# Latent attention with single rotary queries and early keys, and 13 expert slots with the shared expert behind the first group

## The edit

Rotary queries are projected once (64 columns per head, two heads on the partitions of one tile) and multiplied by cosine and sine afterwards. The key latent is projected first, and the keys are projected while the query latent is normed and turned. The causal mask enters the scores by a matmul with the identity; scores, softmax, transposes and outputs go in two halves of eight heads. The expert ring has 13 slots instead of 10; the gate and up weights load in two parts with a semaphore each; the gathered tokens are packed at 10 columns per expert instead of 32. The shared expert's up and down projections move into the first expert group. The bias of the block before is added to the residual early.

```diff
-MOE_W = dict(su=31488, sg=44800, router=46848, eb=46976, sd=29440,
-             ring=(8192, 11264, 14336, 17408, 20480, 35584, 38656, 41728, 0, 3072))
-MOE_T = dict(xg=25344, big=33536, gw=33536, gwT=34560, sm=23552, g=23872, sgt=24032, eg=24544, hh=24800, hT=25056,
-             msk=47008, y=48096)
+L1A_W = dict(qbn=25344, qbp=31488, qa=34560, kva=36096, kbk=37120, kbv=39168, wo=0)
+L1A_T = dict(ql=23552, qlT=23936, ckv=24320, kT=24576, kpe=24960, kn=34560, mask=36608, qc=37120, qs=38144, qn=25344,
+             p=29440, v=27392, pT=25344, o=29440, rows=47872, ropes=48384, ident=48640)
+MOE_W = dict(su=39680, sg=37632, router=48384, eb=48512, sd=25344,
+             ring=(8192, 11264, 14336, 17408, 20480, 41728, 44800, 31488, 34560, 0, 3072, 28416, 38656))
...
+                cs = slice(2 * part, 2 * part + 2)
+                sp.dma_start(slot_gate_up(e)[:, cs, :], moe[e, :, 1024 * part:1024 * part + 1024].rearrange(
+                    "p (c n) -> p c n", c=2)).then_inc(gate_up_in[part][e % SLOTS], 16)
 
             def load_down(e):
                 sp.dma_start(slot_down(e), moe[e, :, GU:SLOT]).then_inc(down_in[e % SLOTS], 16)
 
+            def load_expert(e):
+                load_gate_up(e, 0)
+                load_gate_up(e, 1)
+                load_down(e)
...
             sp.wait_ge(*dve_s["x4"])
-            for e in range(5):
-                load_gate_up(e)
-                load_down(e)
-            sp.wait_ge(*pe_s["qp5"])
-            load_gate_up(5)
-            load_down(5)
+            for e in range(7):
+                load_expert(e)
+            sp.wait_ge(*pe_s["qp5b"])
+            load_expert(7)
             w = MOE_W
-            sp.wait_ge(*pe_s["kn5"])
-            for e in (6, 7):
-                load_gate_up(e)
-                load_down(e)
-            sp.wait_ge(*pe_s["S5"])
-            load(R(w["su"], 2048), "suw", "shared")
+            sp.wait_ge(*pe_s["S5b"])
+            load_expert(8)
             sp.wait_ge(*pe_s["v5"])
             load(R(w["router"], 128), "router", "router")
             sp.dma_start(R(w["eb"], NE), A["ebias"].broadcast_to([P, NE])).then_inc(L["router"], 16)
             sp.dma_start(R(MOE_T["msk"], 64), A["moec"].broadcast_to([P, 64])).then_inc(L["router"], 16)
             load(R(w["sg"], 2048), "sgw", "shared")
-            sp.wait_ge(*pe_s["PT5"])
+            load(R(w["su"], 2048), "suw", "shared")
+            sp.wait_ge(*pe_s["o5b"])
             load(R(w["sd"], 2048), "sdw", "shared_d")
             sp.wait_ge(*pe_s["y5"])
-            for e in (8, 9):
-                load_gate_up(e)
-                load_down(e)
+            for e in (9, 10, 11):
+                load_expert(e)
             for q in range(GROUPS):
                 freed = [e for e in range(PER * q + SLOTS, PER * q + SLOTS + PER) if e < NE]
                 if freed:
                     sp.wait_ge(gu_done, q + 1)
-                for e in freed:
-                    load_gate_up(e)
+                for part in range(2):
+                    for e in freed:
+                        load_gate_up(e, part)
+                if q == 0:
+                    sp.wait_ge(*pe_s["su6"])
+                    load_expert(12)
...
+            project(2, R(w["kva"], KC, 256), xT, 256, KC).then_inc(*pe_s.done("ckv5"))
             project(1, R(w["qa"], KC, 384), xT, 384, KC).then_inc(*pe_s.done("ql5"))
-            project(2, R(w["kva"], KC, 256), xT, 256, KC).then_inc(*pe_s.done("ckv5"))
+            pe.wait_ge(*dve_s["kpe5"])
+            turn(pk[:, 3, 0:P], R(t["ckv"], P))
+            for c in range(2):
+                m = turn(pk[:, 3, (1 + c) * P:(2 + c) * P], R(t["kpe"], 2, P)[:, c, :])
+            m.then_inc(*pe_s.done("kT5"))
+            pe.wait_ge(L["l1a_k"], 64)
+            pe.wait_ge(*dve_s["kT5"])
+            ckT, qlT = R(t["kT"], 3, P), R(t["qlT"], 3, P)
+            kbk = R(w["kbk"], 1, 2048)
+            project_T(4, kbk, ckT, 8, 1)
             pe.wait_ge(*dve_s["ql5"])
-            ql = R(t["ql"], 3, P)
             for c in range(3):
-                m = turn(pk[:, 3, c * P:(c + 1) * P], ql[:, c, :])
+                m = turn(pk[:, 2, c * P:(c + 1) * P], R(t["ql"], 3, P)[:, c, :])
             m.then_inc(*pe_s.done("qlT5"))
-            pe.wait_ge(*dve_s["kpe5"])
-            turn(pk[:, 4, 0:P], R(t["ckv"], P))
-            turn(pk[:, 4, P:2 * P], R(t["kpe"], P)).then_inc(*pe_s.done("kT5"))
-            pe.wait_ge(*dve_s["kT5"])
-            qlT = R(t["qlT"], 3, P)
+            project_T(6, kbk, ckT, 8, 1, m0=8).then_inc(*pe_s.done("kn5"))
+            pe.wait_ge(*dve_s["qlT5"])
             project_T(0, R(w["qbn"], 3, 2048), qlT, H, 3).then_inc(*pe_s.done("qn5"))
-            project_T(4, R(w["qbp"], 3, 2048), qlT, H, 3).then_inc(*pe_s.done("qp5"))
+            pe.wait_ge(*dve_s["kn5"])
+            wqp = R(w["qbp"], 3, 1024)
+            project_T(4, wqp, qlT, 4, 3).then_inc(*pe_s.done("qp5a"))
+            project_T(5, wqp, qlT, 4, 3, m0=4).then_inc(*pe_s.done("qp5b"))
+
+            def place(h):
+
+                return 8 * (h // 8) + 4 * (h % 2) + (h % 8) // 2
+
+            qn, kn, qc5, qs5 = R(t["qn"], H, P), R(t["kn"], H, P), R(t["qc"], 8, P), R(t["qs"], 8, P)
             pe.wait_ge(*dve_s["qn5"])
             pe.wait_ge(*act_s["qn5"])
-            ckT = R(t["kT"], 2, P)
-            pe.wait_ge(L["l1a_k"], 48)
-            project_T(0, R(w["kbk"], 1, 2048), ckT, H, 1).then_inc(*pe_s.done("kn5"))
-            pe.wait_ge(*dve_s["kn5"])
             pe.wait_ge(*act_s["kn5"])
-            qn, qp, kn = R(t["qn"], H, P), R(t["qp"], H, P), R(t["kn"], H, P)
-            for h in range(H):
-                mm(bank4(0, h), qn[:, h, :], kn[:, h, :], start=True, stop=False)
-                m = mm(bank4(0, h), qp[:, h, :], ckT[:, 1, :], start=False, stop=True)
-            m.then_inc(*pe_s.done("S5"))
+            pe.wait_ge(*dve_s["mask5"])
+            for k, half in enumerate("ab"):
+                heads = range(8 * k, 8 * k + 8)
+                for b in range(2):
+                    if k:
+                        pe.wait_ge(*dve_s["qp5b"])
+                    mm(pk[:, 2 + 2 * k + b, :], ident_r[:, :], mask_r[:, :, :], start=True, stop=False, skip_group_check=True)
+                for h in heads:
+                    mm(bank4(2, place(h)), qn[:, h, :], kn[:, h, :], start=False, stop=False, skip_group_check=True)
+                pe.wait_ge(*dve_s["qp5" + half])
+                for q_part, c in ((qc5, 1), (qs5, 2)):
+                    for h in heads:
+                        r = slice(64 * (h % 2), 64 * (h % 2) + 64)
+                        m = mm(bank4(2, place(h)), q_part[r, h // 2, :], ckT[r, c, :], start=False, stop=(c == 2),
+                               skip_group_check=True)
+                m.then_inc(*pe_s.done("S5" + half))
             for b in range(4):
-                m = mm(pk[:, 4 + b, :], ckT[:, 0, :], R(w["kbv"], 2048)[:, b * 512:(b + 1) * 512], start=True, stop=True)
+                m = mm(pk[:, (6 + b) % 8, :], ckT[:, 0, :], R(w["kbv"], 2048)[:, b * 512:(b + 1) * 512], start=True, stop=True)
             m.then_inc(*pe_s.done("v5"))
-            pe.wait_ge(*dve_s["v5"])
+            pr = R(t["p"], H, P)
+            for k, half in enumerate("ab"):
+                pe.wait_ge(*dve_s["P5" + half])
+                for i in range(8 * k, 8 * k + 8):
+                    m = turn(bank4(2, i), pr[:, i, :])
+                m.then_inc(*pe_s.done("PT5" + half))
+            v, pT = R(t["v"], H, P), R(t["pT"], H, P)
             pe.wait_ge(*act_s["v5"])
-            pr = R(t["p"], H, P)
-            for h in range(H):
-                if h % 8 == 0:
-                    pe.wait_ge(*dve_s["P5a" if h == 0 else "P5b"])
-                m = turn(bank4(4, h), pr[:, h, :])
-            m.then_inc(*pe_s.done("PT5"))
-            pe.wait_ge(*dve_s["PT5"])
-            pe.wait_ge(*act_s["PT5"])
-            v, pT = R(t["v"], H, P), R(t["kn"], H, P)
-            for h in range(H):
-                m = mm(bank4(0, h), v[:, h, :], pT[:, h, :], start=True, stop=True)
-            m.then_inc(*pe_s.done("o5"))
-            pe.wait_ge(*dve_s["o5"])
-            pe.wait_ge(*act_s["o5"])
+            pe.wait_ge(*act_s["PT5a"])
+            by_place = sorted(range(H), key=place)
+            for i, h in enumerate(by_place):
+                if i == 8:
+                    pe.wait_ge(*dve_s["PT5b"])
+                m = mm(pk[:, (6 + i // 4) % 8, (i % 4) * P:(i % 4 + 1) * P], v[:, h, :], pT[:, i, :], start=True, stop=True)
+                if i % 8 == 7:
+                    m.then_inc(*pe_s.done("o5" + "ab"[i // 8]))
+            wo, o5 = R(w["wo"], H, D), R(t["o"], H, P)
+            pe.wait_ge(*act_s["o5a"])
             pe.wait_ge(L["l1a_o"], 64)
-            project(4, R(w["wo"], H, D), R(t["qn"], H, P), D, H).then_inc(*pe_s.done("y5"))
+            for i, h in enumerate(by_place):
+                if i == 8:
+                    pe.wait_ge(*dve_s["o5b"])
```

(164 more changed lines are left out.)

33 lines of the change are left out of this document (13 added, 20 removed), and 10 rows, old and new, of tables (DVE_STEPS, PE_STEPS).

## What the kernel has to compute

```python
def _L1_attn_ref(x, ...):                  # 16 heads, nope 128, rope 64, value 128
    q = (_rmsnorm(x @ wq_a, q_a_ln_w) @ wq_b).reshape(b, s, 16, 192)
    q_nope, q_pe = q[..., :128], q[..., 128:]
    ckv = x @ wkv_a
    compressed_kv, k_pe = ckv[..., :128], ckv[..., 128:]
    kv = (_rmsnorm(compressed_kv, kv_a_ln_w) @ wkv_b).reshape(b, s, 16, 256)
    k_nope, v = kv[..., :128], kv[..., 128:]
    q_pe, k_pe = _apply_rope(q_pe), _apply_rope(k_pe)      # k_pe is shared by all heads
    scores = einsum(concat(q_nope, q_pe), concat(k_nope, k_pe)) * 192 ** -0.5
    attn = softmax(where(causal, scores, min))
    return (attn @ v).reshape(b, s, 2048) @ wo
def _moe_forward(x, ...):                  # 32 experts, 10 token places each
    topk_idx, topk_w = _router(x)
    G, U = Xp @ W_gate, Xp @ W_up          # Xp: the tokens gathered for each expert
    Y = (silu(G) * U) @ W_down
    shared = silu(x @ shared_gate.T) * (x @ shared_up.T) @ shared_down.T
    return scatter_add(Y * slots_w) + shared
```

## Baseline

| what | value |
|---|---|
| median of 3 | 1409.27 us (1408.52 to 1418.74) |
| profiled execution, its span | 1404.41 us, 1402.4 us |
| granted TensorE clock, mean | 0.96 of full |
| PE, DVE, ACT, POOL busy | 1263.4, 760.6, 574.1, 380.8 us |
| HBM read, written | 200.54 MB, 51.64 MB |
| expert weights, issue to landing, median | 16.0 us for 1024 KB, 18.0 us for 512 KB |
| last reload's wait in the chain that ended last | 23.25 us |

### Its profile

The page is one execution under the profiler, slowest core; times in us unless marked ns, Lnnn a source line. Parts: engine busy times, 40 slices in busy tenths (PEclk is TensorE's granted clock), DMA queues, the critical chain, the costliest instruction groups (busy, mean ns, idle before and its releaser), DMA issues.

```text
span 1402.4 us, 28075 instructions
## 1 busy us (share of the span) xinstructions
PE 1263.4 (90%) x12618; PEld 959.9 (68%) x12618; DVE 760.6 (54%) x573; ACT 574.1 (41%) x807; POOL 380.8 (27%) x214
## 2 busy tenths in 40 slices
PE   5999999999979999999999999879999996868765
PEld 4876798887766666677777776668878784855211
DVE  1634778996325775553333335368989895243100
ACT  0220554775224444443333333257778781012000
POOL 5320216673316665663243243000000000000000
PEclk9999989999989999999999999999999998979988
DMA  9587435434313344332422422497766551452895
GB/s 269 226 317 303 172 128 168 123 110 148 143 61 121 124 147 150 121 120 105 166 91 105 166 76 90 172 374 259 268 253 233 196 200 74 166 215 90 336 418 242
DMA packets 51654, 253.98 MB, mean 181 GB/s; under 512 B 6208, under 2 KB 7744, under 8 KB 29072
## 3 DMA queue, kind: packets, MB, share of 16 engines
q1 hardware_dynamic: 44480, 238.24, 45.9%
q10 hardware_dynamic: 6048, 11.01, 2.3%
q0 software_dynamic: 1008, 2.95, 0.6%
HBM read 200.54 MB, written 51.64 MB: 180 GB/s over the span
## 4 chain that ended last, share of the span: by engine, by line
PE 72%; DVE 11%; issue 7%; DMA 7%; SPq 1%; ACT 1%; POOL 0%; DVEq 0%; POOLq 0%
PE pk L867 18%; PE pk L614 9%; PE pk L877 9%; PE pk L891 6%; PE pk L920 5%; PE pk L908 5%; DVE big L1690 4%; PE pk L583 4%; PE pk L591 3%; DMA big<-in_moe 3%; PE pk L903 2%; PE pk L824 2%; DVE big L1669 2%; PE pk L1076 2%; DMA big<-k_spill 1%
## 5 line engine op out<-in xcount | busy, mean ns | idle before, releaser
L1669 DVE TENSOR_REDUCE big<-pk 128x4 f32<-128x2048 f32 (+1 forms) x100 | 224.9, 2249 | 248.1 <-PE pk L891 247.9
L1118 ACT ACTIVATE big<-pk 128x512 f32<-128x512 f32 (+5 forms) x136 | 80.9, 608 | 399.2 <-PE pk L614 130.8
L1690 DVE TENSOR_TENSOR big<-big 128x2048 f32<-128x2048 f32 x97 | 222.3, 2292 | 31.7 <-ACT big L1302 11.8
L1281 ACT ACTIVATE big<-pk,cols 128x512 f32<-128x512 f32 (+1 forms) x100 | 68.1, 681 | 210.2 <-PE pk L867 210.2
L515 POOL TENSOR_TENSOR fill_l<-big,fill_h 128x512 fp32r<-128x512 f32 x56 | 113.4, 2030 | 145.7 <-ACT fill_h L1118 145.7
L545 POOL TENSOR_TENSOR key_l<-big,key_h 128x512 fp32r<-128x512 f32 (+1 forms) x100 | 124.8, 1270 | 85.2 <-ACT key_h L1118 85.2
L498 POOL TENSOR_TENSOR rstd<-var,mhalf 128x1 f32<-128x1 f32 (+1 forms) x8 | 4.6, 572 | 440.6 <-DVE var L1709 305.1
L1300 ACT ACTIVATE big<-pk 128x1536 f32<-128x1536 f32 (+2 forms) x98 | 123.8, 1263 | 0.0
L920 PE MATMUL pk<-big 128*32 128x128 f32 x3136 | 109.5, 276 | 8.3 <-issue 6.8
L908 PEld LDWEIGHTS pk<-big 32*128 32x128 f32 x3136 | 107.6, 188 | 9.9 <-issue 6.2
L908 PE MATMUL pk<-big 32*128 32x128 f32 x3136 | 108.8, 272 | 4.8 <-issue 4.7
(11 more groups left out here) (317 smaller groups left out, 2335.8 us busy)
## 6 DMA issues: line engine op xcount, KB each, us to landing
big<-in_moe SPq DMA_DIRECT2D x32, 1024.0 KB, 16.0
big<-in_ctxT SPq DMA_DIRECT2D x24, 1024.0 KB, 6.9
k_spill<-big SPq DMA_DIRECT2D x24, 1024.0 KB, 4.8
big<-k_spill SPq DMA_DIRECT2D x24, 1024.0 KB, 5.0
big<-v_spill SPq DMA_DIRECT2D x24, 1024.0 KB, 5.4
big<-in_moe SPq DMA_DIRECT2D x32, 512.0 KB, 18.0
v_spill<-big SPq DMA_DIRECT2D x10, 1024.0 KB, 4.8
v_spill<-big SPq DMA_DIRECT2D x36, 256.0 KB, 3.5
```

The source lines that it names most:

```text
L1669: V.tensor_reduce(peak[:, b, 4 * g:4 * g + 4], pk[:, 0:4, 0:KEYS[b]], AX, ALU.max).then_inc(max_done, 1)
L1690: V.tensor_tensor(p_sum, p_sum, p_T[T % 2], ALU.add).then_inc(added, 1)
```

## Forecast, written ahead of the run

The prediction took the first freed slot, the bytes streamed behind it and the tail to set the end. Gains of 17 + 6 + 8 + 7 = 38 us, less 1, gave 1372 us, range 1362 to 1386.

## Timing with the edit

The edit saved 3.4% of the run time.

| | before | after |
|---|---|---|
| median, us | 1412.65 (4 runs, 1408.52 to 1418.74) | 1362.12 (4 runs, 1355.54 to 1367.84) |
| ratio, 95% interval | | 0.9662 (0.9631 to 0.9693) |
| the same kernel once more, in a second session | 1411.29 (7 runs) | 1362.85 (4 runs), ratio 0.9656 (0.9634 to 0.9678) |
| span of the profiled run, us | 1402.4 | 1358.7 |
| granted clock, mean | 0.96 | 0.979 |

The account below looks back on a forecast made before the run.

Parts of the forecast that it names:

- The main cause: Last 220 us: the first freed slot's time, the bytes behind it and the tail after the last byte set the end.
- Attention, to the first score: Rotary queries projected once save 5.5 us; early keys take 3.6 us and a 1.4 us copy wait off, query norm 2.
- Scores to residual: From 47 us to some 43: 20 more matmuls cost about 4.5 us, but softmax overlaps and copies go in halves.
- Router to first group: Shared up projection, product and 3.4 us down projection leave the path to the first expert group: some 6 us gained.
- Stream: Expert weights: 13 slots leave 20 experts behind the first group, 75 us for 83, so 8 us gained.
- Tail: After the last weights land: downs queued last and two gate/up chunks done early leave about 8 us of 15, 7 gained.
- The 1 us taken off for groups close behind the stream: Expert groups at the end: 1 us deducted from the summed gain because groups now finish close behind the stream.
- Bias add: The bias add leaves the path ahead of the attention: 0.7 us gained.

## Looking back

### Why the prediction was right, and which terms were off

The measured time was 1362.12 us, against 1412.65 us before. The prediction said 1372 us, range 1362 to 1386, and was right about direction and mechanism and short of the size. It summed 37 us of gain, from 1409 us, and 48 us were measured, so the time lies only 0.1 us inside the lower edge of the range; that it is inside at all owes something to luck. Of the 11 us that were missing, one mis-sized step in the attention gives 4 to 6, the other terms nearly cancel, and 6 to 7 us were not located. The measured sizes below are differences of the first trace of each kernel, with the spread over two traces of each where it matters.

- **The main cause was named rightly: the expert weights stream without a break from the first group's gate and up, and that stream sets the end.** The first group starts 86.0 us behind the norm ahead of the attention instead of 114.6, 28.6 us sooner, and what follows it takes 11.9 us less (103.6 to 91.7): together 40.5 us, the main part of the gain. Put back ahead of it, the shared expert's up and down projections delayed the first group by 6.1 us and the end by 6.2 (183.86 us from that norm to the end against 177.67), and what followed the group kept its 91.8 us. With a ring of ten slots in the changed kernel and nothing else changed the group started when it did, and the rest took 100.6 us instead of 91.7.
- **Attention, to the first score: 12.5 us forecast, 13.0 measured** (45.05 to 32.04 us; 12.0 to 15.3 over two traces of each kernel). Rotary queries projected once and keys in the norm's wait were priced from dense matmul rows. With the keys alone put back behind the queries the first score came 4 to 5 us later. Of that only 3.0 us reached the end, as the next stage ran at a higher granted clock (1.00 against 0.91 and 0.95 in two unedited traces). The forecast had no such term; in the two unedited traces the clock moved up to 1.4 us between stages and nothing in their sum.
- **Scores to residual: the step that was mis-sized. 4 us forecast, 8.2 measured** (47.38 to 39.16 us; 8.2 to 10.0 over two traces of each). It was argued that 16 more score matmuls and four mask matmuls cost 4.5 us, so that a half of the scores would take some 6 us. All scores took 8.9 us where they had taken 7.3, so they cost 1.6 us more and not 4.5. A half took 4.4: the two mask entries 0.55, the 16 plain entries about 1.9, the 32 entries of the 64-row matmuls 2.06, which is what 16 full-row entries cost. Neighbours alternated between row halves (and between two PSUM banks, which no run separates from it): sorted by half they took 2.82 us. With the rotary scores sorted and the first half's softmax held back until all scores were there, the stage took 3.9 to 5.3 us more, 1.5 of it the scores and 2.5 the softmax, and the kernel 5.9 to 6.1 us more from the norm to the end. The rest of the stage's gain lies in copies that go in halves and in a granted clock of 0.91 instead of 0.82; how it splits between them stays open. The Trainium skill, TensorEngine Tiling (Array Packing), Key Properties, says that different tiles can run their matmuls in parallel, and its Theoretical Speedup section gives up to 2 times for a contract dimension of 64. The traces agree that there is a gain, and show it at 2.82 to 2.06 us, 1.4 times from the order alone.
- **Router to first group: 6 us forecast, 7.4 measured** (22.17 to 14.77 us), and 6.1 when the shared projections alone were put back. The rows that the forecast used add up to 7.0: VectorE's wait of 2.86 us for the up projection, 0.7 for the product and 3.44 for the down projection. Selection on VectorE now is the path, as forecast: TensorE's gather waits 1.28 us for its last step.
- **Stream: 8 us forecast, 6.3 measured** (83.1 to 76.8 us). The count of 20 experts for 22 was right; the rate was not kept, 409 GB/s with transfers of 512 KB against about 416 with 1 MB and 512 KB mixed; no run shows that the size of the transfers is the cause. The Trainium skill, DMA: Bandwidth & Descriptors, "Where 436 GB/s comes from", puts the ceiling of the SBUF ports at 435 GB/s, and says that about 358 GB/s of HBM per core binds loads like these. On the one core used here both streams ran above the second figure and 4 to 6% under the first, so for the second the measurement decides.
- **Tail: 7 us forecast, 5.8 measured** (15.2 to 9.4 us behind the last byte; 13.8 in the second trace of the kernel before, so 4.3 to 5.8). The 1 us taken off for groups close behind the stream was already part of that.
- **Bias add: 0.7 us forecast and seen**, one VectorE add of 0.69 us less ahead of the norm.

The terms measured in the traces sum to 41 us. The gap to the measured 48 us, 6 to 7 us, was not located. The stretch ahead of the change started its last add anywhere from 1179 to 1191 us in eight traces of either kernel and its variants, later the longer TensorE was busy with the same instructions (1103 to 1117 us), so it can hide a difference of that size; no trace shows that it does.

### What to carry to other kernels

Where weights stream through a ring to the very end, find the instruction that frees the first slot: work ahead of it costs its full length, and the same work behind it can be free, as the shared expert's 6.1 us was. Count the bytes left behind that instruction, not the slots: three more slots moved only two experts. When a contraction has 64 rows, let neighbouring matmuls alternate between the two row halves, as here with a PSUM bank for each, before pricing them as full ones.

### What the runs showed of the hardware that was not expected

- 64-row float32 matmuls of 128 columns: 32 entries took 2.06 us alternating between row halves (each with its own PSUM bank) and 2.82 us sorted by half; 16 full-row entries took 1.95 us. So an entry of 64 rows was the cheaper one even in sorted order.
- The granted clock shifts time between stages. The same 32 output entries took 5.75 us in the changed kernel and 3.74 us in the variant with late keys, whose stage ran at 1.00 of full, the upper of the two levels, instead of 0.91. A stage time without its clock says little at the scale of 2 us.
- One and the same code ahead of the change reached its last add between 1179 and 1191 us in eight traces. TensorE was busy from 1103 to 1117 us with the same 11699 entries there, at a mean granted clock of 0.98 or 0.97, and GpSimd's 128x512 subtractions averaged from 1670 to 2030 ns.
